# Down projection of a post-norm layer as seven block products instead of eight, with three of the weight combinations streamed from scratch memory

**Profile.** One profiled execution on the slowest core, in us unless ns is written; L12 is line 12 of the kernel. 1 busy time (PEld: TensorE's weight loads), 2 busy tenths in 40 slices (PEclk: granted clock), 3 DMA queues, 4 the chain that ended last, 5 costly groups with the idle time before them and its releaser, 6 DMA issues.

```text
span 1556.0 us, 24118 instructions; the slowest of 8 cores (1551.5 to 1556.0 us)
## 1 busy us (share of the span) xinstructions
PE 1524.3 (98%) x8888; PEld 725.9 (47%) x8888; DVE 623.9 (40%) x1041; ACT 462.8 (30%) x679; POOL 213.5 (14%) x398
## 2 busy tenths in 40 slices
PE   6899999999999999999999999999999999999998
PEld 2444445444454444544445444454445444455444
DVE  0663127423364323632247322572326623266213
ACT  1542233322333223332233322433224322233110
POOL 7002120011101111011110121101111011100100
PEclk9999999999999999999999999999999999999999
DMA  9998985498856989379883898748987489783911
GB/s 150 203 195 157 159 128 111 87 174 155 141 97 97 173 154 142 79 123 167 151 136 70 144 172 143 122 90 136 173 142 129 86 140 170 123 143 80 166 26 55
DMA packets 126531, 205.68 MB, mean 132 GB/s; under 512 B 56528, under 2 KB 64848, under 8 KB 126416
## 3 DMA queue, kind: packets, MB, share of 16 engines
q0 software_dynamic: 62624, 157.31, 64.4%
q1 hardware_dynamic: 63792, 46.82, 11.9%
HBM read 316.81 MB, written 16.78 MB: 214 GB/s over the span
## 4 chain that ended last, share of the span: by engine, by line
PE 95%; DMA 2%; ACT 1%; DVE 1%; issue 0%; POOL 0%; SPq 0%; DVEq 0%; ACTq 0%; POOLq 0%
PE sc L536 42%; PE dn L421 21%; PE dn L490 7%; PE dn L334 5%; PE pvb L334 5%; PE dn L341 3%; PE pvb L341 2%; PE sc L334 2%; PE sc L382 2%; PE pvb L401 2%; DMA wv<-wv_d 1%; DMA gu<-wgu_d 1%; PE sc L341 1%; DMA rotb<-qraw 0%; ACT wd L666 0%
## 5 line engine op out<-in xcount | busy, mean ns | idle before, releaser
L536 PE MATMUL sc<-y_fm,gu 128*128 128x512 bf16 (+1 forms) x2656 | 585.8, 376 | 1.9 <-DMA gu<-wgu_d 1.5
L536 PEld LDWEIGHTS sc<-y_fm,gu 128*128 128x128 bf16 x2656 | 258.5, 98 | 310.4 <-issue 2.8
L901 DVE TENSOR_TENSOR h_sb<-pt,sc 128x512 bf16<-128x512 bf16 x190 | 130.6, 688 | 622.3 <-PE sc L536 590.0
L421 PE MATMUL dn<-wd,h_sb 128*128 128x512 bf16 x1512 | 337.7, 379 | 0.0
L701 ACT ACTIVATE pt<-sc,consts 128x512 bf16<-128x512 f32 x190 | 130.6, 688 | 321.2 <-PE sc L536 321.1
L421 PEld LDWEIGHTS dn<-wd,h_sb 128*128 128x128 bf16 x1512 | 142.6, 98 | 169.7
L666 ACT ACTIVATE pt<-sc,consts 128x1024 f16<-128x1024 f32 x112 | 129.7, 1201 | 214.9 <-PE sc L382 214.9
L1044 POOL DMA_DIRECT2D gu<-wgu_d x165 | 87.7, 531 | 612.0 <-PE sc L536 571.9
L490 PE MATMUL dn<-wo,attn_fm 128*128 128x512 f16 x496 | 112.1, 379 | 0.0
L862 DVE SCALAR_TENSOR_TENSOR r<-dn,consts,y_tm 128x512 f32<-128x512 f32 x62 | 46.6, 751 | 107.7 <-PE dn L421 107.7
L805 DVE TENSOR_TENSOR pt<-pt,mask 128x1024 f16<-128x1024 f16 x112 | 74.6, 686 | 22.8 <-ACT pt L666 21.3
(11 more groups left out here) (167 smaller groups left out, 1160.4 us busy)
## 6 DMA issues: line engine op xcount, KB each, us to landing
gu<-wgu_d POOLq DMA_DIRECT2D x165, 512.0 KB, 6.8
qk<-wqk_d POOLq DMA_DIRECT2D x96, 256.0 KB, 7.4
out_tm<-r SPq DMA_DIRECT2D x31, 512.0 KB, 3.5
rotb<-qraw SPq DMA_DIRECT2D x224, 64.0 KB, 5.6
xt<-x_tm POOLq DMA_DIRECT2D x30, 256.0 KB, 6.1
x<-x_fm POOLq DMA_DIRECT2D x14, 512.0 KB, 13.0
wd<-wgu_d POOLq DMA_DIRECT2D x12, 512.0 KB, 70.3
wd<-wd_d POOLq DMA_DIRECT2D x24, 256.0 KB, 10.8
```

What stands on the lines that cost most here:

```text
L421: mm = e.matmul(out=bank(D_BANK[p]), lhsT=h_sb[:, hc * TILE + w * 128:hc * TILE + (w + 1) * 128], rhs=wd[:, hc * 1024 + half * 512:hc * 10 ...
L536: mm = e.matmul(out=bank(b0 + part)[:, w0 * 128:w1 * 128], lhsT=wt[:, part * 1024 + dc * 128:part * 1024 + (dc + 1) * 128], rhs=y_fm[:, dc ...
L901: e.tensor_tensor(out=h_sb[:, hc * TILE:(hc + 1) * TILE], in0=a_sb[hc % 2], in1=bank(gu_bank(t, hc) + 1), op=ALU.mult).then_inc(G["h"], 1)
```

**Starting point.**

| what | value |
|---|---|
| time, median of 3 runs | 1557.55 us (1557.47 to 1558.98) |
| span of the profiled execution, slowest core | 1556.0 us (cores 1551.5 to 1556.0) |
| PE (TensorE matmul) busy | 1524.3 us, 98% of the span |
| DVE (VectorE) busy | 623.9 us, 40% |
| ACT (ScalarE) busy | 462.8 us, 30% |
| moved by DMA | 205.68 MB, mean 132 GB/s |

**Reference program.**

```python
x = _layernorm(x + _L0_attn_ref(x, L0_attn_W_qkv, L0_attn_W_out), axis=-1)   # 16 heads of 64, rotary, window 128
# feed-forward, weights int32 in -127..127, scaled by 1/127
gate = jnp.einsum('bsd,hd->bsh', x, wg)
up = jnp.einsum('bsd,hd->bsh', x, wu)
h = jax.nn.silu(gate) * up
x = _layernorm(x + jnp.einsum('bsh,dh->bsd', h, wd), axis=-1)
```

**Patch.** For tiles 1 to 7 the hidden width (24 chunks) and the output width are each cut in two, and the four rows of a tile make two pairs, (0, 2) and (1, 3). For each pair the two by two by two block product is done as seven products of 12 chunks instead of eight, with Winograd's combinations; some sums of products are left to PSUM accumulation (a product that does not start a bank). A tile's down projection is thus 14 products of 12 matmuls instead of 8 pieces of 24. Tile 0 keeps the old form.

VectorE makes the combinations of h (`sum_h`, `form_1`, `form_6`, `form_3`: in bf16, three 128x1536 of each pair and twelve sums of 128x256) and, once, those of the weights in place (`form_w`). It adds each of the 14 products to its output row (`add`) instead of each of 8 pieces. Three sets of weights (those of products 6, 3 and 7, 1.5 MB each) do not fit beside the others and lie in scratch memory in HBM. For each of tiles 1 to 6 they are read back in five parts of 1.5 MB: three through the gate and up buffers, from GpSimd's queue (`ring_forms`), and two laid into the buffers of the next tile's input and of the attention output (`aside_forms`), from ScalarE's queue. The loads of the next tile's input (`x16_load`) and its first query and key weights are issued later for that. The last tile reads its three sets back into the freed value and output weights and the gate and up buffers. `y_tm` and `y_fm` become f16.

```diff
+SEQ = [(2, 0), (6, 0), (1, 0), (5, 0), (3, 0), (4, 0), (7, 0), (7, 1), (2, 1), (6, 1), (5, 1), (1, 1), (3, 1), (4, 1)]
+TAIL = [(6, 0), (2, 0), (1, 0), (5, 0), (3, 0), (7, 0), (4, 0), (7, 1), (6, 1), (2, 1), (1, 1), (5, 1), (3, 1), (4, 1)]
+NK = NT - 1
+KC = HC // 2
+TARGET = {1: (1, 1, -1), 2: (0, 1, -1), 3: (0, 1, 1), 4: (0, 0, 1), 5: (1, 1, 1), 6: (1, 0, -1), 7: (1, 0, 1)}
+FORMS_NEEDED = {(6, 0): 4, (1, 0): 4, (3, 0): 5, (1, 1): 6, (6, 1): 7, (3, 1): 8}
+IN_RING = [(6, 0), (7, 1), (3, 1)]
+RING_OF = {(6, 0): 0, (7, 0): 1, (7, 1): 1, (3, 1): 2}
+ASIDE = {(3, 0): 0, (6, 1): 1}
+SCRATCH = {6: 0, 3: 1, 7: 2}
+ROWS = [0, 2, 3, 1]
...
+        h4 = h_sb.ap().rearrange("p (c w n) -> p c w n", c=HC, w=WPT)
+        wd3 = wd.ap().rearrange("p (c n) -> p c n", c=HC)
+        by_chunk = lambda ap: ap.rearrange("p (c n) -> p c n", c=KC)
...
+        aside = [x16b[:, 0:2048], x16b[:, 2048:4096], yfb[:, 0:2048]]
+        def h_form(k, m, pair):
+            if m == 2:
+                return h4[:, 0:KC, pair, :]
+            if m == 4:
+                return h4[:, KC:HC, pair, :]
+            if m == 7:
+                return h4[:, KC:HC, pair + 2, :]
+            if m == 5:
+                return h4[:, 0:KC, pair + 2, :]
+            if pair == 1:
+                return {1: h4[:, 0:KC, 0, :], 6: h4[:, 0:KC, 2, :], 3: h4[:, KC:HC, 0, :]}[m]
+            if m == 3:
+                return by_chunk(yfb[:, 2048:3584])
+            return by_chunk(qkb[:, 0:1536] if m == 6 else qkb[:, 1536:3072])
...
+            def product(k, i, c0=0, c1=KC):
+                m, pair = order_of(k)[i]
+                t, tail, n = k + 2, k == NK - 1, 14 * k
+                ringed, laid = RING_OF.get((m, pair)), ASIDE.get((m, pair))
+                if c0 == 0:
+                    if (m, pair) in FORMS_NEEDED:
+                        e.wait_ge(G["hform"], 8 * k + FORMS_NEEDED[m, pair])
+                    if m == 5:
+                        e.wait_ge(G["hsum"], KC * (k + 1))
+                    if k == 0 and i == 0:
+                        e.wait_ge(G["wform"], 24)
+                    if tail:
+                        if i >= 2:
+                            e.wait_ge(G["m_ad"], n + i - 1)
+                        if m in (6, 3):
+                            e.wait_ge(G[f"tail{m}"], 48)
+                    elif i in (8, 9):
+                        e.wait_ge(G["r1"], 8 * t + i - 7)
+                    elif i >= 2:
+                        e.wait_ge(G["m_ad"], n + {2: 2, 3: 1, 4: 3, 5: 5, 6: 4, 7: 6, 10: 9, 11: 10, 12: 12, 13: 13}[i])
+                for c in range(c0, c1):
+                    if m not in (3, 6, 7):
+                        x, half = {1: (c, 0), 2: (c, 1), 4: (KC + c, 0), 5: (KC + c, 1)}[m]
+                        rhs = wd3[:, x, 512 * half:512 * half + 512]
+                    elif tail and m != 7:
+                        rhs = tail_home[m][:, 512 * c:512 * c + 512]
+                    elif laid is not None and not tail:
+                        if c % 4 == 0:
+                            e.wait_ge(G[f"aside{c // 4}"], 16 * (2 * k + laid + 1))
+                        rhs = aside[c // 4][:, 512 * (c % 4):512 * (c % 4) + 512]
+                    else:
+                        r = stream_slot(t, c // 4 if tail else 3 * ringed + c // 4)
+                        if c % 4 == 0:
+                            e.wait_ge(gu_ld[r % 3], 16 * (r // 3 - 3))
+                        rhs = gu[r % 3][:, 512 * (c % 4):512 * (c % 4) + 512]
+                    mm = e.matmul(out=bank(product_bank(k, i)), lhsT=h_form(k, m, pair)[:, c, :], rhs=rhs,
+                                  start=(c == 0 and m in (2, 6, 7)), stop=(c == KC - 1), skip_group_check=True)
+                    if c in (3, 7) and (m, pair) in IN_RING and not tail:
+                        mm.then_inc(G["used"], 1)
+                if c1 == KC:
+                    mm.then_inc(G["m_mm"], 1)
...
-                    for p in range(NPAIR - 1):
-                        d_bank_free(t, p)
-                        down(prev, p, 0, HC)
-                    d_bank_free(t, 7)
-                    down_quarters(prev)
+                    product(NK - 1, 1, 0, 6)
+                    product(NK - 1, 0)
+                    product(NK - 1, 1, 6, KC)
+                    for i in range(2, 13):
...
+                    if t > 1:
+                        k = t - 2
+                        if p == 0:
+                            product(k, 0)
+                        scores(t, 2 * p + 1)
+                        if p == 0:
+                            product(k, 1)
+                        elif p == 1:
+                            product(k, 2)
+                            product(k, 3, 0, 6)
+                        elif p == 2:
+                            product(k, 3, 6, KC)
+                            product(k, 4)
+                        elif p == 3:
+                            product(k, 5)
+                            product(k, 6)
+                        elif p == 4:
+                            product(k, 7)
+                            outp(t, 0)
+                        elif p == 5:
+                            product(k, 8)
+                            product(k, 9)
+                            product(k, 10)
+                        elif p == 6 and t < NT - 1:
+                            product(k, 11)
+                            outp(t, 1, (0,))
+                            product(k, 12)
+                            outp(t, 1, (1,))
+                        elif p == 6:
+                            outp(t, 1, (0,))
+                            product(k, 11)
+                            outp(t, 1, (1,))
+                        elif t < NT - 1:
+                            product(k, 13)
+                            outp(t, 2)
+                        else:
+                            product(k, 12)
+                            outp(t, 2)
+                        continue
                     if p == 0:
                         down(prev, 0, 0, HC // 2)
...
+            def aside_forms(t, m):
+                if m == 3:
+                    if t == 2:
+                        e.wait_ge(G["form_st"], 16 * 9)
+                    e.wait_ge(G["v_mm"], 8 * (t + 1))
+                    e.wait_ge(G["u_mm"], HC * t)
+                else:
+                    e.wait_ge(G["m_mm"], use_of(t - 2, 3, 0))
+                for g in range(3):
+                    e.dma_start(out=aside[g], in_=wform_d[3 * SCRATCH[m] + g]).then_inc(G[f"aside{g}"], 16)
...
+            def sum_h(t, hc):
+                e.wait_ge(G["h"], 24 * t + hc + 1)
+                e.tensor_tensor(out=h_sb[:, hc * TILE + 256:(hc + 1) * TILE],
+                                in0=h_sb[:, hc * TILE + 256:(hc + 1) * TILE],
+                                in1=h_sb[:, hc * TILE:hc * TILE + 256], op=ALU.add).then_inc(G["hsum"], 1)
+            def form_1(k, pair, nth, c0=0, c1=KC):
+                if c0 == 0 and pair == 0:
+                    e.wait_ge(G["qk_mm"], 16 * min(k + 3, NT))
+                if pair == 1:
+                    e.wait_ge(G["m_mm"], 14 * k + order_of(k).index((2, 0)) + 1)
+                    e.wait_ge(G["hform"], 8 * k + nth - 1)
+                e.wait_ge(G["hsum"], KC * k + c1)
+                e.tensor_tensor(out=h_form(k, 1, pair)[:, c0:c1, :], in0=h4[:, c0:c1, pair + 2, :],
+                                in1=h4[:, KC + c0:KC + c1, pair + 2, :], op=ALU.subtract).then_inc(G["hform"], 1)
...
+            def sum_w7(g):
+                e.wait_ge(G["wd"], 16 * HC)
+                e.tensor_tensor(out=four(aside[g]), in0=wd3[:, 4 * g:4 * g + 4, 0:512],
+                                in1=wd3[:, KC + 4 * g:KC + 4 * g + 4, 0:512], op=ALU.add).then_inc(G["wsum7"], 1)
+            def form_w(n):
+                c, step = 2 * (n // 4), n % 4
+                w11, w12 = wd3[:, c:c + 2, 0:512], wd3[:, c:c + 2, 512:1024]
+                w21, w22 = wd3[:, KC + c:KC + c + 2, 0:512], wd3[:, KC + c:KC + c + 2, 512:1024]
+                if n == 0:
...
+                elif step == 2:
+                    e.wait_ge(G["wform"], n)
+                    e.tensor_tensor(out=w11, in0=w11, in1=w22, op=ALU.add).then_inc(G["wform"], 1)
+                else:
+                    e.wait_ge(G["wform"], n)
+                    e.tensor_tensor(out=w22, in0=w11, in1=w12, op=ALU.subtract).then_inc(G["wform"], 1)
+            def add(k, i):
+                m, pair = order_of(k)[i]
+                part, half, sign = TARGET[m]
+                w, tail, n = pair + 2 * part, k == NK - 1, 14 * k + i
...
+                if among[0] < i:
+                    e.wait_ge(G["m_ad"], 14 * k + among[0] + 1)
+                kept = w == 1 and k == NK - 2
+                if kept:
+                    e.wait_ge(G["y1"], 1)
+                e.scalar_tensor_tensor(out=row[:, hs], in0=bank(product_bank(k, i)),
+                                       scalar=consts[:, 2:3] if sign > 0 else consts[:, 6:7],
```

(228 more changed lines are left out.)

374 lines of the change are left out of this document (253 added, 121 removed).

**Forecast.** TensorE was taken to bound the kernel where the change acts: 1557.5 us, less 37.5 for matmuls, plus 10 allowed for new waits, gives 1530 us, 8 times in 10 between 1519 and 1550.

**After the run.** Change in run time: +2.2%.

The changed kernel takes 1596.45 us (median) against 1558.26 us for the kernel before in the same job: slower, ratio 1.0224, 95% interval 1.0190 to 1.0257. One of its four executions ran in a slower state of one half of the chip (1751.53 us; the others took 1586.28 to 1600.39 us), and every ratio in this document, always to the kernel before in the same job, leaves such executions out. A time given for an experiment is its ratio times the 1558.9 or 1560.0 us of the kernel before beside it.

A forecast was written before the change was run, and what follows sets the result against it.

The forecast's parts named there:

- The saving: Down projection, seven tiles: 168 matmuls at 0.223 us leave TensorE's path, 37.5 us, all counting if no new waits arise.
- The DMA term: Attention stretch: 7.9 MB a tile needs 31 us against 28 free; first set and input load may come a little late.
- VectorE's term: Attention: 8.6 us more work fits, but products wait for additions, a few tenths at several of 14, about 1 us a tile.
- The way to the slower side: Streamed sets near the casting queue's rate need 38 us, 10 over free; six tiles wait 60 us: 1580 us; slower 0.11.

**Why the prediction was wrong.**

The prediction was 1530 us, 28 us faster; the kernel took 1596 us, 38 us slower. The main cause: the weight combinations that are read back from HBM during attention delay TensorE. With only 32 of every 2048 columns of them moved, and nothing else changed, the time fell from 1587 to 1552 us (both measured with plain copies in place of the DMA transposes, which leave out the turning). When only the two sets on ScalarE's queue lost their bytes, 28 of those 35 us were gone already.

**The saving: right.** 168 matmuls at 0.223 us, 37.5 us, were to leave the path. With the streamed bytes, most of VectorE's combinations and the last tile's bunched loads taken away, the kernel took 1534 us, 0.0164 or 26 us under the kernel before; of the other 12 us, by the stretches of the traces, some 6 stay in the attention of tiles 2 to 6 (366 us on most cores instead of 387, where the whole saving would make it 360), nearly 3 in the last tile's and the rest at the ends.

**The DMA term: the step that failed.** It compared a whole stretch's need, 31 us of engine time, with what the stretch left free, 28 us, and allowed a few microseconds for a late first set. The rate was not the fault: the sets on ScalarE's queue, 18.88 MB, took 3.6% of 1590.9 us, so 330 GB/s where 253 had been taken, and GpSimd's queue took 105 us more of engine time for 37.75 MB more, 360 GB/s; at the lower of the two a tile's 7.9 MB need 24 us, an estimate. The free time was smaller than the sum had it, since the streamed sets hold the gate and up buffers: three gate and up loads that used to be issued ahead of a tile's attention now fall into it, and in one tile on core 3 the DMA engines were busy for 76 of its 83 us instead of 43 of 77. But what TensorE waited for was one transfer. A transfer has a window, from when its buffer is free to when it is wanted, and that of the first set's third part is 4.4 us (793.0 to 797.4 us in one tile of the trace) while it took 11 us to land. The reason lay in the diff: that part is issued after the last gate and up step, and ScalarE starts another 1.5 MB within half a microsecond of it. The wait was 18.8 us a core over six tiles. With ScalarE's transfer put off until the first set had landed, it fell from 17.7 us (with plain copies) to 1.2 us and 11 us were gained, but 10.9 us of waiting came up before the next set: the moment was wrong, and in the one other moment that was tried most of the wait came back. The input load, whose lateness was also allowed for, landed in 9.6 us instead of 13.0, and TensorE never waited for it.

The Trainium skill, "DMA: Bandwidth & Descriptors", section "Rules for kernel authors", says that spreading DMAs over issuing engines for bandwidth doesn't help, because they all run on the same 16 engines. The trace agrees: the two sets on ScalarE's queue slowed GpSimd's, whose third part came 6.6 us late beside them, and hardly at all (0.5 us a core over the whole kernel) without their bytes.

**The clock: left out.** While TensorE stood 6.6 us, its granted clock fell from 1.00 to 0.50, 1.2 GHz, and the matmuls after it ran at that until it was back. Over the kernel the mean granted clock went from 0.997 or 0.998 to 0.984 to 0.990: 1% of some 1570 us, so at most some 16 us. Part of that fell while TensorE stood: it had matmuls under way at 0.50 for 19 to 44 us a core (27 on average) instead of 3 to 7 (4), and half of the difference, an estimate of 12 us a core, is lost to it. It went with the waits in the runs that took those away and is contained in their gains. The Trainium skill, "TensorE: Matmul & The Clock Gate", section "What's actually happening", says that the throttled state is the default and that activity releases it; the trace agrees in the 0.50 of that wait.

**VectorE's term: mis-sized.** A few tenths at several of 14 products, 1 us a tile, were allowed. Measured were 16.0 us a core over the tiles, over 2 us a tile. The pieces were priced rightly (0.747 us an addition, 0.951 a combination); their order was not followed. With plain copies the waits were 16.8 us, without the streamed bytes 7.8 us, and with most of the combinations taken out too 2.3 to 3.4 us, for a gain of 9 us. So about half went with the streamed bytes, beside which VectorE's additions themselves stood late (4.0 to 11.5 us a core waiting for stores of earlier output rows, none without the bytes), and most of the rest from combinations that stand ahead of the additions which free TensorE's two banks.

**The last tile: not looked at.** Since the streamed sets hold the gate and up buffers and the next input's buffer, seven loads of gate and up come bunched in the middle of its attention, where the kernel before had issued five of them by 2 us into it and the other two between the transposes. Its attention took 74.6 to 99.5 us instead of 65.5, the late first set and additions included, and one core waited 29 us for a transpose. On that core, the slowest of the profile, the last tile's attention alone lost 34 us and that of tiles 2 to 6 together 8; on the next, less than 1 us faster, it was 9 and 28. Plain copies in place of the transposes gained 7 us in all, not clear of the noise; taking the bytes of the seven loads away, from the kernel without streamed bytes and with few combinations, gained another 10 us.

**The way to the slower side** that was named, sets that move at nearer the casting queue's 157 GB/s, need 10 us a tile more than is free and bring the time to 1580 us, was right that six tiles would wait for the sets, but not in why: they moved at 330 GB/s or more, and the first one's last part was issued too late and beside another. The slower side was given one chance in nine.

Taken away one after the other, and so in this order only (the first row is not clear of the noise), these make up the distance from the 1.0224 of the changed kernel to the 0.9759 that 37.5 us saved would give:

| taken away | ratio after it | us of 1559 |
|---|---|---|
| transposes made plain copies | 1.0180 | 7 |
| bytes of ScalarE's two sets | 1.0003 | 28 |
| bytes of GpSimd's three sets | 0.9957 | 7 |
| most combinations of h in attention | 0.9902 | 9 |
| bytes of the last tile's bunched loads | 0.9836 | 10 |
| not taken away | | 12 |

What stays open: whether an order of loads exists with which the last tile's transposes are quick and gate and up not late. None was run; the bytes were only taken away. Nor is it shown what GpSimd's three sets alone cost, or where single waits of up to 10.1 us for copied attention rows come from that are left without the streamed bytes.

**What to carry to other kernels.**

A saving of 2.4% of the time in matmuls whose operands are streamed from HBM is bought with transfers that must each land in a window, on an engine that hardly waited before. Write for each transfer when its buffer comes free, when it is wanted, and what else is on the 16 DMA engines then; a free share averaged over the stretch says nothing of the first of them. On a TensorE that is busy 98% of the span a wait of several microseconds also costs the clock that follows it: here 6.6 us of standing brought it to 1.2 GHz.

**What the runs showed of the hardware.**

- A 512 KB transfer of bf16, which on that core landed in 5.8 us in the median, took 11 us when 1.5 MB were issued from another engine's queue within half a microsecond of it.
- A DMA transpose beside bunched loads stretched from 3.9 us to landing, the median of the kernel before on core 5, to 30 us (issued from 1417.62, landed by 1447.97), and its issue alone took 9.89 us. In the other cores' last tiles the longest wait of an output projection for one was 10.15 us.
- Matmuls with an f16 moving operand and bf16 weights took the same time as with both in bf16: gate and up's 2656 were busy 585.8 us before and after.
